# A fused adaLN block with linear attention and a mixture of experts on one core: the attention loop over batches written out

## The chip, the cores and the metric

The kernel runs on one core of one Trainium2 chip. A core has five engines that run their own instruction streams and meet at semaphores: TensorE (PE in the profile, its weight loads PEld), VectorE (DVE), ScalarE (ACT), GpSimd (POOL) and SyncE (SP), which issues the DMAs here. The metric is the device time of one execution in microseconds (us). The kernel before took 540.95 us (median of three runs, 539.57 to 541.61).

## The reference, cut to what matters

```python
mod = (silu(c) @ wmod).reshape(8, 6, 1, -1)          # sa, ca, ga, sb, cb, gb
h = layernorm(x) * (1 + ca) + sa                      # x: 8 batches x 1024 rows x 128
x = x + ga * linear_attention(h)                      # 16 heads of 8
h = layernorm(x) * (1 + cb) + sb
x = x + gb * moe(h)                                   # 8 experts, top 2, one shared

# linear_attention, causal, one row i after the other:
s = s + einsum('bhd,bhm->bhdm', k_i, v_i)
z = z + k_i
out_i = einsum('bhd,bhdm->bhm', q_i, s) / (einsum('bhd,bhd->bh', q_i, z) + 1e-6)
```

with q and k passed through elu + 1. The changed lines belong to the attention and to the two norms around it; the experts follow in a second stage that the change leaves alone.

## The kernel before, in words

The 8192 rows lie in 64 chunks of 128 rows, 8 chunks per batch (`CPB = 8`, `NCH = 64`). The attention is a software pipeline: every engine runs a function `step(b, c)` once per chunk, and inside one step it works on several chunks at different lags (the helper `at(b, c, lag)` gives batch, chunk and number of a lagged chunk). In a step

- PE projects chunk n-1 to q, k, v (lines 461 and 462), transposes q and the attention output (473, 476), forms the running sums of the outer products k v^T in three banks `ps_c` (501, 504), adds the chunk to the state `ps_s` (511), transposes the two normed inputs (`xn` in 489 and 543), makes the router's logits (546), the part of the output that comes from earlier chunks (551, 556) and the output projection (523, 524).
- ACT copies `v_aug` (748), makes `e_qk` (751), the normed inputs `xn` (722, 737), the copies `qT` and `valT` (762, 765), the modulated second norm `h2T_w` and `hi_w` (777, 779), the state's copy `s_full` (785) and the modulated first norm `hT` (799). Once per batch, in step c=0, it also copies the batch's modulation into `mod2` (771) and `mod1` (789); the trace calls both `mod`.
- DVE makes `qk` (935), the numerators `nd` (960), the products `prod` (943), their sum `red` (986), the normed values `val` (977) and the residual (996); in even steps the row statistics (914) and in odd steps their aggregates `agg` (919).
- POOL makes the outer products `kv` (379), the masked state `s_bd` (391), the low part `lo_w` (399) and, in odd steps, the norm factors from `agg`: `ve`, `rstd`, `neg_mean`, `nmr` (354 to 365), which ACT's `xn` waits for.

Step c=2 has no matmul of line 511 and no `s_full` (the chunk is the last of its batch), step c=3 none of line 556 (it is the first).

Batch 0 is written out with Python integers. Batches 1 to 7 run in one hardware loop per engine (`Fori(1, B)`, lines 426, 591, 822 and 1085), in which `b` is a register: the addresses that depend on `b` and the values of the waits are computed by register instructions ahead of the instruction that needs them. The last steps, of batch 8, drain the pipeline and are written out. Where `b` is an integer, a few helpers choose more finely: `pair_cols` leaves out the statistics of chunks past the end, and `stat_before` counts them.

The order of work on each engine is the order of the code. SP's stores of the second norm follow `h2w_free`, four steps at a time.

Of the kernel before, what the change touches and what calls it, by code (L numbers as in the profile page):

```python
# [36 lines left out]
def adaln_block(nc, x_in, wq, bq, wk, bk, wv, bv, wo, bo, gate_w, lb_bias, eg_w, eu_w, ed_w,  # L37
                sg_w, su_w, sd_w, cond, wmod, out):
    B, S, D = x_in.shape
    E, I, _ = eg_w.shape  # L40
    NCH = B * S // P
# [4 lines left out]
    with ExitStack() as ctx:  # L46
# [6 lines left out]
        def sem(name):  # L53
            return ctx.enter_context(nc.semaphore(name))
# [138 lines left out]
        x_loaded = [sem(f"x_loaded{b}") for b in range(B)]  # L193
# [56 lines left out]
        def stat_before(pair):  # L250

            if isinstance(pair, int):
                return sum(2 if p < 4 or p > NCH // 2 else 4 for p in range(pair))
            return 4 * pair - 8

        def logits_apart(b, c):
# [78 lines left out]
        def _(pool):  # L335
# [31 lines left out]

            def step(b, c):
                _, c2, n2 = at(b, c, 2)
                if not isinstance(n2, int) or 0 <= n2 < NCH:  # L370

# [51 lines left out]

            for c in range(CPB):
                step(0, c)
            with pool.Fori(1, B) as b:
                for c in range(CPB):
                    step(b, c)
            for c in range(CPB):
# [10 lines left out]
        def _(pe):  # L440
# [13 lines left out]
            def step(b, c):  # L454

                _, c1, r = at(b, c, 1)
                if valid(r):
                    pe.wait_ge(s["hT_done"], r + 1)
# [4 lines left out]
                        .then_inc(s["qkv_done"], 1)  # L463

                _, c3, q = at(b, c, 3)
                _, c5, v = at(b, c, 5)
                if valid(q):
                    pe.wait_ge(s["elu_done"], q + 1)
# [118 lines left out]
            for c in range(3, CPB):  # L587
                if c == 5:
                    pe.wait_ge(gabo_moved, 48)
                step(0, c)  # L590
            with pe.Fori(1, B) as b:
                for c in range(CPB):
                    step(b, c)
            for c in range(CPB):
# [104 lines left out]
        def _(act):  # L699
# [40 lines left out]
            def step(b, c):  # L740

                _, c1, r = at(b, c, 1)
                if valid(r):
                    act.wait_ge(s["qkv_done"], r + 1)
# [7 lines left out]
                if not isinstance(b, int) or b > 0:  # L752
                    xn1(b, c)

                _, c3, q = at(b, c, 3)
                b5, c5, v = at(b, c, 5)
                if valid(v):
# [61 lines left out]
            A(dw[:, 0:UNITS - 1, :].rearrange("p u d -> p (u d)"), ps_c[2][:], ACT.Copy).then_inc(s["setup_act"], 1)  # L819
            for c in range(2, CPB):  # L820
                step(0, c)
            with act.Fori(1, B) as b:
                for c in range(CPB):
                    step(b, c)
            def exp_of(part):
# [73 lines left out]
        def _(dve):  # L899
# [21 lines left out]
            def step(b, c):  # L921
# [28 lines left out]
                if prev_pairs:  # L950

                    lo, hi = pair_cols(b, c - 1)
                    pair = b * 4 + (c - 1) // 2 + 1
                    dve.wait_ge(s["stat_done"], stat_before(pair) + hi - lo)

                    wait_count(dve, "ln_done", pair - 1)
# [40 lines left out]
                if pairs:  # L997

                    lo, hi = pair_cols(b, c)
                    pair = b * 4 + c // 2 + 1  # L1000
                    dve.wait_ge(s["agg_done"], stat_before(pair))
                    if lo == 0:
                        statistics((0, 1), (ts(no + 2, P), ts(no + 3, P)))
                    if hi == 4:
                        dve.wait_ge(s["x1_done"], no - 4)
                        statistics((2, 3), (bass.ds(no * P - 6 * P, P), bass.ds(no * P - 5 * P, P)))
                    if isinstance(b, int) and b == B:
                        dve.wait_ge(s["stat_done"], stat_before(pair) + hi - lo)
                        dve.wait_ge(s["ln_done"], pair - 1)
                        mean_var((c // 2 + 1) % 2, lo, hi)  # L1010
# [24 lines left out]
            for c in range(CPB):  # L1035
# [44 lines left out]
                if c == 6:  # L1080
                    dve.wait_ge(x_loaded[1], 16)
                step(0, c)
            for b in range(2, B):
                dve.wait_ge(x_loaded[b], 16)
            with dve.Fori(1, B) as b:
                for c in range(CPB):
                    step(b, c)


# [182 lines left out]
```

## Time and profile before

| | before |
|---|---|
| median of 3 runs | 540.95 us |
| the profiled execution, its own time | 540.34 us |
| its span, first to last instruction | 538.6 us |
| PE busy | 496.6 us (92%), 2511 instructions |
| PE's weight loads | 364.0 us (68%) |
| DVE busy | 438.8 us (81%) |
| ACT busy | 336.3 us (62%) |
| POOL busy | 241.9 us (45%) |
| granted TensorE clock, mean | 0.976 |

The span holds a setup of some 25 us, the attention to about 300 us, its drain and the router to about 345 us, and the experts after that. Register, branch and semaphore instructions are not counted as busy; they appear in the chain of waits and as idle time that ends by "issue". Matmuls are pipelined and their ends modelled, so the weight loads show best when PE begins something.

### The profile page before, as it was taken

The numbers are of one execution on the slowest core, as the hardware profiler recorded it, in microseconds if no ns is written. First come the engines' busy times: TensorE is split into PE (matmuls) and PEld (weight loads), VectorE is DVE, ScalarE is ACT, GpSimd is POOL, SyncE is SP. The second block draws the span as 40 slices with busy tenths as digits, with TensorE's granted clock in tenths as the row PEclk, the third lists the DMA queues.
The fourth block names the chain that finished last, engine by engine and source line by source line (L and its number), as shares of the span: only waits on it lengthen the run. The fifth ranks groups of instructions, "written<-read, shape, count | busy, mean of one in ns | idle before, by whom it ended". The sixth has DMA issues, their size and how long they took to land.

```text
span 538.6 us, 11684 instructions
## 1 busy us (share of the span) xinstructions
PE 496.6 (92%) x2511; PEld 364.0 (68%) x2527; DVE 438.8 (81%) x1119; ACT 336.3 (62%) x929; POOL 241.9 (45%) x349
## 2 busy tenths in 40 slices
PE   2799999999999999999999946699999999999996
PEld 1567677776776777767777634477777777777774
DVE  5889999999999999999999997766666566666664
ACT  1445677777777777777767645265656655665653
POOL 4676787887777878887778832000000000000000
PEclk9999999999999999999999986799999999999999
DMA  7900011101110111011101111000000010100001
GB/s 206 229 2 2 1 41 39 39 0 39 39 39 0 39 39 39 0 39 39 39 0 39 40 41 39 1 19 20 21 19 19 19 38 1 39 19 19 19 21 39
DMA packets 24888, 18.65 MB, mean 35 GB/s; under 512 B 2315, under 2 KB 20646, under 8 KB 24870
## 3 DMA queue, kind: packets, MB, share of 16 engines
q1 hardware_dynamic: 24870, 18.44, 10.9%
q8 instruction: 7, 0.11, 0.1%
q14 instruction: 11, 0.09, 0.1%
HBM read 5.85 MB, written 4.19 MB: 19 GB/s over the span
## 4 chain that ended last, share of the span: by engine, by line
PE 76%; issue 7%; POOL 6%; ACT 4%; DVE 4%; DMA 1%; POOLq 0%; ACTq 0%; SPq 0%; DVEq 0%
PE ps_c L501 15%; PE ps_a L462 7%; POOL kv L379 4%; PE ps_a L461 3%; PE ps_i L556 2%; PE ps_i L524 2%; PE ps_q L609 2%; PE ps_i L609 2%; PE ps_s L639 2%; PE ps_s L511 2%; PE ps_c L504 2%; PE ps_c L639 2%; PE ps_t L609 2%; PE ps_q L610 2%; PE ps_t L611 2%
## 5 line engine op out<-in xcount | busy, mean ns | idle before, releaser
L501 PE MATMUL ps_c<-kv,tri 128*128 128x384 f32 (+1 forms) x384 | 128.1, 454 | 0.0
L379 POOL TENSOR_TENSOR kv<-qk,v_aug 128x1024 f32<-128x1024 f32 x64 | 126.1, 1971 | 3.6 <-DVE qk L935 3.6
L943 DVE TENSOR_TENSOR prod<-ps_c,qk 128x384 f32<-128x384 f32 x192 | 99.3, 545 | 0.7 <-PE ps_c L501 0.5
L1190 DVE TENSOR_TENSOR hid_lo<-hid,hid_hi 128x512 fp32r<-128x512 f32 x78 | 54.1, 693 | 44.7 <-ACT hid_hi L847 43.6
L986 DVE TENSOR_REDUCE red<-prod 128x144 f32<-128x1152 f32 x64 | 85.4, 1334 | 0.0
L501 PEld LDWEIGHTS ps_c<-kv,tri 128*128 128x128 f32 x384 | 64.1, 192 | 30.2 <-issue 11.4
L847 ACT ACTIVATE hid_hi<-hid 128x512 fp32r<-128x512 f32 x80 | 50.7, 633 | 47.8 <-DVE hid L1176 44.6
L462 PE MATMUL ps_a<-w_qkv,hT 128*128 128x384 f32 x128 | 53.1, 497 | 0.0
L737 ACT ACTIVATE xn<-x_all,nmr,rstd 128x128 f32 (+1 forms) x64 | 31.7, 495 | 24.1 <-POOL nmr L365 24.1
L748 ACT ACTIVATE v_aug<-ps_a 128x128 f32<-128x128 f32 x64 | 24.8, 388 | 27.8 <-PE ps_a L462 27.7
L1176 DVE TENSOR_TENSOR hid<-silu_g,ps_i 128x512 f32<-128x512 f32 x40 | 27.4, 686 | 17.0 <-PE ps_i L611 16.3
L360 POOL TENSOR_TENSOR rstd<-ve,half_m 128x4 f32<-128x4 f32 (+1 forms) x36 | 34.6, 961 | 7.4 <-POOL ve L354 6.7
L391 POOL TENSOR_TENSOR s_bd<-s_full,head_mask 128x144 f32<-128x144 f32 x56 | 27.5, 490 | 21.2 <-ACT s_full L785 21.2
L799 ACT ACTIVATE hT<-ps_t,mod 128x128 f32<-128x128 f32 x64 | 29.4, 460 | 11.9 <-PE ps_t L546 8.0
L935 DVE SCALAR_TENSOR_TENSOR qk<-e_qk,ps_a 128x256 f32<-128x256 f32 x64 | 26.7, 417 | 11.2 <-ACT e_qk L751 9.3
L1176 DVE TENSOR_TENSOR hid<-silu_g,ps_q 128x512 f32<-128x512 f32 x40 | 27.5, 687 | 10.2 <-PE ps_q L611 9.5
L842 ACT ACTIVATE silu_g<-ps_a 128x512 f32<-128x512 f32 x40 | 24.0, 600 | 16.2 <-PE ps_a L625 11.5
L785 ACT ACTIVATE s_full<-ps_s 128x144 f32<-128x144 f32 x56 | 16.4, 292 | 28.2 <-PE ps_s L511 28.2
L722 ACT ACTIVATE xn<-x_all,nmr,rstd 128x128 f32 (+1 forms) x64 | 31.7, 495 | 2.7 <-POOL nmr L365 1.9
L777 ACT ACTIVATE h2T_w<-ps_t,mod 128x128 f32<-128x128 f32 x64 | 30.4, 474 | 3.9 <-PE ps_t L489 2.6
L399 POOL TENSOR_TENSOR lo_w<-h2T_w,hi_w 128x128 fp32r<-128x128 f32 x64 | 29.2, 456 | 6.7 <-ACT hi_w L779 6.7
L914 DVE BATCH_NORM_STATS2 st<-x_all 128x6 f32 (+1 forms) x130 | 28.5, 282 | 4.1 <-DMA x_all<-in_L_attn_x_dram 3.8
(224 smaller groups left out, 1277.3 us busy)
## 6 DMA issues: line engine op xcount, KB each, us to landing
x_all<-in_L_attn_x_dram SPq DMA_DIRECT2D x8, 512.0 KB, 6.9
h_hi<-hi_w SPq DMA_DIRECT2D x16, 256.0 KB, 2.3
h_lo<-lo_w SPq DMA_DIRECT2D x16, 256.0 KB, 2.4
out_dram<-x_all SPq DMA_DIRECT2D x16, 256.0 KB, 2.3
wmod_sb<-in_L_wmod_dram SPq DMA_DIRECT2D x1, 384.0 KB
raw_g<-L_ffn_expert_gate_w_dram SPq DMA_DIRECT2D x1, 256.0 KB
raw_u<-n_L_ffn_expert_up_w_dram SPq DMA_DIRECT2D x1, 256.0 KB
raw_d<-L_ffn_expert_down_w_dram SPq DMA_DIRECT2D x1, 256.0 KB
```

Source lines behind the costliest of these rows:

```text
L360: nc.gpsimd.tensor_tensor(rstd[:, par, lo:hi], ve[:, lo:hi], half_m[:, lo:hi], ALU.pow)\
L379: nc.gpsimd.tensor_tensor(kv[:, c2 % 2, :].rearrange("p (m h d) -> p m h d", h=HEADS, m=HD), k_b.broadcast_to(shape), v_b.broadcast_to(shape),
L462: mm(ps_a[:, 0:3 * P], hT[:, c1 % 2, :], w_qkv[:], start=False, stop=True)\
L501: last = mm(ps_c[k][:, 0:w], tri[:], kv[:, c3 % 2, k * BANKW:k * BANKW + w], start=True, stop=True)
L609: mm(out_ps, w_hi, x_hi, start=start, stop=False, skip_group_check=True)
L722: A(xn[:, c % 2, :], x_all[:, ts(a, P)], ACT.Identity, bias=nmr[:, par, col:col + 1], scale=rstd[:, par, col:col + 1]).then_inc(s["xn_done ...
L737: A(xn2[:, j, :], x_all[:, bass.ds((2 * b * CPB + 2 * (c - 7)) * (P // 2), P)], ACT.Identity, bias=nmr[:, par, 2 + j:3 + j], scale=rstd[:, ...
L847: A(hid_hi[:, j % 2, :], hid[:, j % 2, :], ACT.Copy).then_inc(s["hi_done"], 1)
L943: V.tensor_tensor(prod[:, cols].rearrange("p (m x) -> p m x", x=P), ps_c[k][:, 0:BANKW].rearrange("p (m x) -> p m x", x=P), qk[:, c3 % 4, ...
L986: V.tensor_reduce(red[:], prod[:].rearrange("p (r d) -> p r d", d=HD), AX_X, ALU.add)\
L1176: V.tensor_tensor(hid[:, j % 2, :], silu_g[:, j % 2, :], ps_u[j % 2][:], ALU.mult)\
L1190: V.tensor_tensor(hid_lo[:, j % 2, :], hid[:, j % 2, :], hid_hi[:, j % 2, :].bitcast(F32), ALU.subtract).then_inc(s["lo_done"], 1)
```

## The change

The four hardware loops over the batches 1 to 7 become Python loops, so `b` is an integer in them. The addresses and the values of the waits are constants, and helpers that asked whether `b` is an integer take their other branch. VectorE's six waits for the loads of batches 2 to 7, which stood ahead of its loop, move into step c=6 of the batch before each. `stat_before` counts two statistics less for the one pair that now leaves out the chunks past the end (batch 7, step c=6).

```diff
             if isinstance(pair, int):
-                return sum(2 if p < 4 or p > NCH // 2 else 4 for p in range(pair))
+                return sum(2 if p < 4 or p >= NCH // 2 else 4 for p in range(pair))
             return 4 * pair - 8
...
-            with pool.Fori(1, B) as b:
+            for b in range(1, B):
                 for c in range(CPB):
                     step(b, c)
...
-            with pe.Fori(1, B) as b:
+            for b in range(1, B):
                 for c in range(CPB):
                     step(b, c)
...
-            with act.Fori(1, B) as b:
+            for b in range(1, B):
                 for c in range(CPB):
                     step(b, c)
...
-            for b in range(2, B):
-                dve.wait_ge(x_loaded[b], 16)
-            with dve.Fori(1, B) as b:
+            for b in range(1, B):
                 for c in range(CPB):
+                    if c == 6 and b < B - 1:
+                        dve.wait_ge(x_loaded[b + 1], 16)
                     step(b, c)
```

ACT where batch 1 begins, step c=0, before (`REGISTER_ALU` and `ISA` are register instructions; the names in brackets are the semaphores waited for):

```order
L822 UNCONDITIONAL_BRANCH
L822 ISA
L271 ISA [waits qkv_done]
L271 REGISTER_ALU [waits ktv_done]
L748 ACTIVATE v_aug<-ps_a 128x16x8 [waits kv_done]
L271 REGISTER_ALU
L751 ACTIVATE e_qk<-ps_a,neg 128x256 [waits elu_done]
L719 ISA
L271 ISA [waits ln_done]
L722 ISA [waits xnT_done]
L722 ACTIVATE xn<-x_all,nmr,rstd 128x128
```

The same place now:

```order
L748 ACTIVATE v_aug<-ps_a 128x16x8 [waits kv_done,ktv_done,qkv_done]
L751 ACTIVATE e_qk<-ps_a,neg 128x256 [waits elu_done]
L722 ACTIVATE xn<-x_all,nmr,rstd 128x128 [waits xnT_done,ln_done]
L762 ACTIVATE qT<-ps_q 128x128 [waits inter_done,qT_ps,valT_ps]
L765 ACTIVATE valT<-ps_q 128x128 [waits y_done]
```

No activation moves against another; the register instructions between them are gone, and the waits stand with the activations.

POOL in step c=1 of the loop, where it makes the norm factors, before:

```order
L379 TENSOR_TENSOR kv<-qk,v_aug 128x1024 [waits C_done]
L352 ISA
L354 TENSOR_TENSOR ve<-agg,eps 128x4 [waits ln_done,agg_done]
L356 REGISTER_ALU
L271 ISA [waits ve_done]
L271 REGISTER_ALU [waits xn_done]
L360 TENSOR_TENSOR rstd<-ve,half_m 128x4 [waits xn2_done]
L362 TENSOR_TENSOR neg_mean<-agg,minus 128x4
```

And now:

```order
L379 TENSOR_TENSOR kv<-qk,v_aug 128x1024 [waits C_done,v_done,elu_done]
L354 TENSOR_TENSOR ve<-agg,eps 128x4 [waits ln_done,agg_done]
L360 TENSOR_TENSOR rstd<-ve,half_m 128x4 [waits xn_done,ve_done]
L362 TENSOR_TENSOR neg_mean<-agg,minus 128x4
L365 TENSOR_TENSOR nmr<-neg_mean,rstd 128x4 [waits rstd_done]
```

Again the work is the same and in the same order, without the four register instructions. PE and DVE change in the same way; SP does not change.

## Rows read from the trace of the kernel before

**Rows 1.** Busy time by engine, first pass of the loop and second pass.
```profile
core 0: us, PE busy (x) PEld busy (x) DVE busy (x) ACT busy (x) POOL busy (x), PEclk, DMA share, GB/s
51.22:87.56 36.34, 35.27 (x198) 25.82 (x197) 34.66 (x105) 26.35 (x90) 28.28 (x40) 1.00 0.08 30
87.56:123.68 36.12, 35.28 (x199) 25.81 (x197) 34.67 (x105) 26.36 (x90) 28.28 (x40) 1.00 0.08 29
```

**Rows 2.** Timeline of PE's weight loads: first load of each step.
```profile
164.77 0.10 PEld L461 LDWEIGHTS ps_a<-bias_parts,ones_b 128*128 128x128 bf16 x1 [0.17 <-ACT hT L799]
...
169.24 0.10 PEld L461 LDWEIGHTS ps_a<-bias_parts,ones_b 128*128 128x128 bf16 x1 [0.17 <-ACT hT L799]
...
173.66 0.10 PEld L461 LDWEIGHTS ps_a<-bias_parts,ones_b 128*128 128x128 bf16 x1 [0.46 <-ACT hT L799]
...
178.09 0.10 PEld L461 LDWEIGHTS ps_a<-bias_parts,ones_b 128*128 128x128 bf16 x1 [0.17 <-ACT hT L799]
...
186.94 0.10 PEld L461 LDWEIGHTS ps_a<-bias_parts,ones_b 128*128 128x128 bf16 x1 [0.17 <-ACT hT L799]
...
191.52 0.10 PEld L461 LDWEIGHTS ps_a<-bias_parts,ones_b 128*128 128x128 bf16 x1 [0.33 <-issue]
...
196.46 0.10 PEld L461 LDWEIGHTS ps_a<-bias_parts,ones_b 128*128 128x128 bf16 x1 [0.23 <-ACT hT L799]
```

**Rows 3.** Chain of waits, 190.9 to 196.5: start us, us, what.
```profile
191.39 0.17 issue
...
194.08 0.10 ACT mod L771
...
194.70 0.46 ACT hi_w L779
...
195.80 0.29 PE ps_i L556 x2
```

**Rows 4.** Chain of waits, 168 to 169.
```profile
168.03 0.10 issue
```

**Rows 5.** Timeline, norm factors in the loop, step c=1.
```profile
199.17 0.37 DVE L919 BATCH_NORM_AGGREGATE agg<-st 128x2 f32<-128x6 f32 x4
...
200.06 1.01 POOL L360 TENSOR_TENSOR rstd<-ve,half_m 128x4 f32<-128x4 f32 x1 [0.24 <-POOL ve L354]
...
201.66 0.50 ACT L737 ACTIVATE xn<-x_all,nmr,rstd 128x128 f32 x1 [0.76 <-POOL nmr L365]
```

**Rows 6.** Timeline, the same with constants, batch 0, step c=7.
```profile
45.16 0.38 DVE L919 BATCH_NORM_AGGREGATE agg<-st 128x2 f32<-128x6 f32 x4
...
45.90 1.01 POOL L360 TENSOR_TENSOR rstd<-ve,half_m 128x4 f32<-128x4 f32 x1
...
47.39 0.50 ACT L737 ACTIVATE xn<-x_all,nmr,rstd 128x128 f32<-128x128 f32 x1 [0.85 <-POOL nmr L365]
```

**Rows 7.** Chain of waits, 172 to 174.1, step c=3.
```profile
172.50 0.26 PE ps_s L511 x2
...
172.78 0.27 ACT s_full L785
...
173.15 0.47 ACT hT L799
```

**Rows 8.** Timeline of ACT with constants, batch 0, step c=6.
```profile
41.77 0.29 ACT L785 ACTIVATE s_full<-ps_s 128x144 f32<-128x144 f32 x1 [1.43 <-PE ps_s L511]
41.96 0.46 ACT L799 ACTIVATE hT<-ps_t,mod 128x128 f32<-128x128 f32 x1
```

**Rows 9.** PE's instructions of the loop's own line.
```profile
L591 PEldq COMPARE_BRANCH  x7: 83/215/238, 82.3 to 299.1; - x7
```

**Rows 10.** Instruction packets, 51 to 88 (none from 88 to 300): packets, MB, share.
```profile
q8 instruction: 2, 0.03, 0.3%
q14 instruction: 3, 0.02, 0.3%
```

**Rows 11.** Page, part 6: a store of 256 KB, issue to landing.
```profile
h_hi<-hi_w SPq DMA_DIRECT2D x16, 256.0 KB, 2.3
```

## The prediction

> **What bounds the kernel now.** I read the page's busy table first, then the busy time by stretches of the loop that goes, then PE's timeline and the chain of waits in one batch, and last the register instructions and the instruction packets. Only the attention of batches 1 to 7 changes, some 250 us of the span. One batch there takes 36.12 us, in which PE is busy for 35.28 us and DVE for 34.67 us [rows 1]; the clock column says 1.00, so TensorE has its upper level, 2.4 GHz, all through. Two engines are nearly full, and neither ACT nor POOL is; what can be won is the time in which PE does not work, not the length of ACT's or POOL's lists.
>
> PE's busy time is modelled, so I take its pace from the first weight load of each step [rows 2]. A full step takes 4.42 to 4.43 us (178.09 to 186.94 is two of them, 8.85). That is PE's own floor: all such steps have the same length although the other engines' lists differ from step to step. The eight steps of a batch, from the second to the last row and on, are: c=2 4.47, c=3 4.42, c=4 4.43, c=5 and c=6 8.85 together, c=7 4.58, c=0 4.94, and c=1 like a full step, which sums to 36.12. Against the floor three things stand out. Step c=7 is 0.16 too long and c=0 is 0.52 too long. Step c=2 lacks the state's matmul, 0.26 [rows 7], and is still no shorter than a full one, so it loses 0.30 (4.47 - (4.42 - 0.26), rounded). Step c=3 lacks the matmul with `s_bd`, 0.29 [rows 3], and is no shorter either: it loses 0.29. Together that is 1.27 us per batch, the most that anything done to waits can give while PE's work stays: 7 x 1.27 = 8.9 us.
>
> **The change part by part.** The matmuls, activations and vector instructions stay as they are and in their order on every engine. What goes: in each of seven batches the loop's own instructions on four engines, and the register instructions that make wait values and addresses, which stand between an engine's real instructions and, where the wait is on a computed value, can't be done with ahead of it. I price each of the four losses by what of it is such an instruction.
>
> Step c=7 into c=0, 0.16. The chain has 0.17 us of "issue" on PE there, after the last matmul of the step and before the first of the next, waiting for no other engine [rows 3]. In it lie PE's branch, its longest piece with 0.215 us in the median [rows 9], and the register work for `hT_done` behind it. All of it goes: 0.16. The first entry into the loop has register work in the same place, so I count seven.
>
> Step c=0, 0.52. The chain leaves PE for ACT: `qT`, `valT`, `mod`, `h2T_w`, `hi_w`, and back to PE's transpose. The copy of the modulation is real work and stays. From the start of `mod`'s share at 194.08 to the start of `hi_w` at 194.70 are 0.62 us [rows 3], in which `mod`, the wait for it, one wait computed in a register and `h2T_w` lie. Where the same pair of activations follows one another without a computed wait, as `s_full` and `hT` with constants, they start 0.19 apart [rows 8] where the loop has 0.37 [rows 7]. This step has two such places on the chain, ahead of `v_aug` (behind ACT's own branch) and ahead of `h2T_w`, and a third ahead of `hT`. If each gave the whole 0.18, the loss would be gone; if only one did, 0.18 would come back. Since the wait for `mod2_done` itself stays, and then PE's own work becomes the limit again, I take half of the loss, 0.27.
>
> Step c=2, 0.30. PE waits for ACT's `hi_w` (0.10 of issue [rows 4], and then a transpose whose 0.11 or so of cost is not overlapped). ACT's list up to `hi_w` is back to back there and begins late, because `xn` ahead of it waited for POOL's norm factors. That chain is one I can see both ways. In the loop, from the end of `agg` (199.17 + 0.37 = 199.54) to the start of `xn` (201.66) are 2.12 us [rows 5]. In batch 0, with constants, they are 45.54 to 47.39, 1.85 us [rows 6]. Between `agg`'s end and `rstd`'s start, 0.52 become 0.36. The chain gets 0.27 shorter; I take 0.27 of the 0.30.
>
> Step c=3, 0.29. PE waits for `hT`, which follows `s_full` on ACT, which follows the state's matmul. `s_full` to `hT` starts are 0.37 apart in the loop [rows 7] and 0.19 with constants [rows 8]. I take 0.18.
>
> The sum is 0.16 + 0.27 + 0.27 + 0.18 = 0.88 us per batch. It supposes that DVE keeps up. DVE has 36.12 - 34.67 = 1.45 us to spare per batch, and 0.57 after the change; that is 0.07 per step, and DVE's load is uneven (statistics in even steps, aggregates in odd ones), so part of what PE wins will be lost waiting for it. Some comes back, since DVE's waits for `e_qk` lose their register work too. Between 0.88 and the branch alone, 0.16, I take 0.75, near the upper end, because three of the four terms rest on pairs of rows that show the same instructions with and without registers. 7 x 0.75 = 5.2 us.
>
> The two statistics and two aggregates that go in batch 7 lie on DVE beside PE's work; I price them at nothing (with the cover gone they would give some tenths of a us, once). DVE's waits for the loads of batches 2 to 7 are met already where they stand now, ahead of its loop, so they can't cost anything later.
>
> What the change adds is code. Each engine's stream gets six more copies of its loop body, and they have to be fetched. In the first pass five packets of instructions arrive, and in the passes after it none [rows 10]. The first pass is such a copy: everything in it is fetched for the first time. It takes 36.34 us against 36.12 in the second [rows 1]. If all of that difference were fetching, six more copies would cost 1.3 us; I take zero, because the first pass also differs in how it is entered, and keep 1.3 for the range.
>
> The Trainium skill, Runtime: NRT & Kernel Launch, section Instruction fetch mechanics, says that the sequencer streams straight code ahead of need and that a taken branch to a page outside its window stalls for a transfer. The trace has no instruction packet in passes two to seven, so no back edge here pays that stall, and by this rule alone neither kernel stalls and the fetches change nothing.
>
> The profiled execution took 540.34 us with a span of 538.6. 540.34 - 5.2 = 535.1. The median of the runs shown, 540.95, is 0.1% above that execution, within their own spread; I forecast 535.2.
>
> **The rivals.** *Only the branch counts.* The register instructions run beside matmuls and cost nothing on the path, or DVE takes over at once: 7 x 0.16 = 1.1 us, 539.8 against the median. For it: PE's full steps are at their floor with all the register work in them, and DVE is 96% busy. Against it: steps c=0, c=2 and c=3 are off the floor, through chains on ACT and POOL in which that work stands in line. Chance 0.15. The Trainium skill, Advanced Engine Details and Errata, section Control Flow Timing, gives some 108 ns for a compare-and-branch; the row here has 215 ns on PE. By the page's figure six taken branches would give an estimated 0.65 us, which belongs to this rival too.
>
> *All the lost time comes back.* 7 x 1.27 = 8.9 us, 532.0. DVE would then have 0.2 us to spare per batch. Chance 0.10 for a gain of 7 us or more.
>
> *Fetching the written-out code stalls an engine.* Six more copies at five packets each are 30 fetches. PE's are two per copy, so 12. A late one would hold PE for up to the time of a transfer, at most about the 2.3 us of a 256 KB store from issue to landing [rows 11]. All 12 late would be 27.6 - 5.2, 563.4. It decides from four late ones on (9.2 - 5.2 = 4.0 us slower, 545.0). Against it stands the first pass, in which five packets cost at most 0.22 us in all. Chance 0.07.
>
> *The change doesn't do what it says* can be left out: no register instruction stands in the new code of the loops.
>
> **How the numbers follow.** My forecast, 2.7 to 7 us of gain, has a chance of 0.68, the full return 0.10, the branch alone or a gain below 2.7 us 0.15, fetch stalls 0.07. No change can be told from a difference within 0.5%, 2.7 us, so 538.2 to 543.7 is the same. Faster: 0.68 + 0.10 = 0.78. The branch alone gives "same", and so does a small part of the fetch case: 0.15. Slower: 0.07. The range reaches from the full return, 532.0, to the branch alone at about 539.2 (1.1 us off the median less the runs' own scatter).
>
> **What would show it.** In the changed profile the first weight loads of the steps (line 461) should be 4.42 apart in c=1 and in c=4 to c=7, about 4.67 in c=0, 4.2 in c=2 and 4.24 in c=3; a batch should take 35.2 to 35.4 us. From `agg`'s end to `xn` there should be 1.85 us, from `s_full` to `hT` 0.19. Instruction packets should appear all through 88 to 300 us. If steps that are at the floor now get longer, DVE has become the bound, and if single steps of a batch show PE idle by "issue" for a us or more near an instruction packet, the fetch rival is right. I would be wrong in kind if the losses in c=2 and c=3 stayed while the register instructions are gone.

## The result, and the profile after it

The changed kernel takes 528.84 us (median of 4 runs, 527.74 to 529.10) where the kernel before, run beside it, takes 541.16 (539.57 to 541.61). The ratio is 0.9771, with a 95% interval of 0.9755 to 0.9787: 12.3 us faster. The forecast was 5.2 us and a time of 535.2; the result lies below the range of 532.0 to 539.2. The direction was right, the size was wrong by more than two times.

The page of the changed kernel, its busy line, its instruction queues and the chain's shares:

```profile
PE 489.9 (93%) x2511; PEld 364.4 (69%) x2527; DVE 435.6 (83%) x1115; ACT 333.1 (63%) x929; POOL 242.3 (46%) x349
...
q8 instruction: 18, 0.29, 0.2%
q14 instruction: 28, 0.22, 0.1%
...
POOL 39%; PE 38%; issue 16%; DVE 3%; ACT 1%; DMA 1%; POOLq 1%; SPq 0%; DVEq 0%; ACTq 0%
```

The second pass, which answers to [rows 1], by engine (columns as there):

```profile
85.31:119.71 34.40, 34.26 (x199) 25.80 (x197) 34.34 (x105) 25.96 (x90) 28.38 (x40) 1.00 0.09 33
```

A batch takes 34.40 us against 36.12. PE's busy time fell from 35.28 to 34.26 with the same matmuls, and DVE's from 34.67 to 34.34 with the same vector work. The granted clock is 1.00 in both. So part of what the busy column called work was waiting: the column can't serve as a floor. The chain's new share of POOL, 39% (6% before), can't be read as a new bound either: no run took work from POOL, and the matmul records further down show TensorE with next to no room of its own in the full steps.

The first weight load of each step, steps c=3 to c=6 of one batch, answering to [rows 2]:

```profile
162.94 0.10 PEld L461 LDWEIGHTS ps_a<-bias_parts,ones_b 128*128 128x128 bf16 x1
...
167.23 0.10 PEld L461 LDWEIGHTS ps_a<-bias_parts,ones_b 128*128 128x128 bf16 x1 [0.33 <-ACT hT L799]
...
171.52 0.10 PEld L461 LDWEIGHTS ps_a<-bias_parts,ones_b 128*128 128x128 bf16 x1
...
175.81 0.10 PEld L461 LDWEIGHTS ps_a<-bias_parts,ones_b 128*128 128x128 bf16 x1
```

A full step takes 4.29 us, not the 4.42 that the prediction called PE's floor. From the first to the last projection of batches 1 to 7 it is 253.0 us before (46.76 to 299.76) and 240.95 after (46.63 to 287.58), 12.05 us less: nearly all of the gain is here.

To see where, I cut every step at two events: the start of the first matmul with the logits (L546) and the start of `hT` on ACT. A step is then L461 to L546, L546 to `hT`, and `hT` to the next L461. Worked out from the start times in the two traces, batch 4, in us:

| step | before: L461-L546, L546-hT, hT-L461, sum | after |
|---|---|---|
| c=0 | 3.912, 0.513, 0.512, 4.94 | 3.594, 0.374, 0.508, 4.48 |
| c=1 | 3.454, 0.459, 0.510, 4.42 | 3.454, 0.325, 0.508, 4.29 |
| c=2 | 3.499, 0.458, 0.511, 4.47 | 3.360, 0.325, 0.510, 4.19 |
| c=3, c=5, c=6 | 3.454, 0.459, 0.510, 4.42 | 3.454, 0.325, 0.509, 4.29 |
| c=4 | 3.467, 0.458, 0.512, 4.44 | 3.454, 0.325, 0.512, 4.29 |
| c=7 | 3.454, 0.458, 0.670, 4.58 | 3.453, 0.325, 0.509, 4.29 |

L546 to `hT` falls by 0.134 in all eight steps (0.139 in c=0), 1.07 us a batch. The rest: c=0 another 0.32, c=7 0.16 behind `hT`, c=2 0.14, c=4 0.01; c=1 nothing more. The sum is 1.70 us, and the two passes differ by 1.72.

### The profile page after: what moved, and what is told of

Read it like the earlier page. It is cut to its first block, busy times and chain, and to the rows that moved or that the text cites. A ratio compares the mean times of both kernels' runs of the same rounds, so it can differ in the third digit from the quotient of the medians.

```text
span 526.0 us, 10230 instructions
## 1 busy us (share of the span) xinstructions
PE 489.9 (93%) x2511; PEld 364.4 (69%) x2527; DVE 435.6 (83%) x1115; ACT 333.1 (63%) x929; POOL 242.3 (46%) x349
## 3 DMA queue, kind: packets, MB, share of 16 engines
HBM read 5.85 MB, written 4.19 MB: 19 GB/s over the span
## 4 chain that ended last, share of the span: by engine, by line
POOL 39%; PE 38%; issue 16%; DVE 3%; ACT 1%; DMA 1%; POOLq 1%; SPq 0%; DVEq 0%; ACTq 0%
POOL kv L379 23%; POOL rstd L360 6%; POOL lo_w L399 5%; PE ps_q L609 2%; PE ps_i L609 2%; PE ps_s L639 2%; PE ps_c L639 2%; PE ps_t L609 2%; PE ps_q L610 2%; PE ps_t L611 2%; PE ps_t L610 2%; PE ps_s L642 2%; PE ps_q L611 2%; PE ps_c L642 2%; PE ps_s L640 2%
## 5 line engine op out<-in xcount | busy, mean ns | idle before, releaser
L737 ACT ACTIVATE xn<-x_all,nmr,rstd 128x128 f32<-128x128 f32 x64 | 31.4, 491 | 20.1 <-POOL nmr L365 20.1
L842 ACT ACTIVATE silu_g<-ps_a 128x512 f32<-128x512 f32 x40 | 23.9, 599 | 16.3 <-PE ps_a L625 11.6
L722 ACT ACTIVATE xn<-x_all,nmr,rstd 128x128 f32<-128x128 f32 x64 | 31.5, 491 | 2.7 <-POOL nmr L365 1.9
L799 ACT ACTIVATE hT<-ps_t,mod 128x128 f32<-128x128 f32 x64 | 29.3, 458 | 5.3 <-PE ps_t L546 4.4
L914 DVE BATCH_NORM_STATS2 st<-x_all 128x6 f32<-128x128 f32 x128 | 28.1, 278 | 4.1 <-DMA x_all<-in_L_attn_x_dram 3.6
L779 ACT ACTIVATE hi_w<-ps_t,mod 128x128 fp32r<-128x128 f32 x64 | 30.4, 476 | 0.0
```

The lines of the kernel that those rows point to most:

```text
L722: A(xn[:, c % 2, :], x_all[:, ts(a, P)], ACT.Identity, bias=nmr[:, par, col:col + 1], scale=rstd[:, par, col:col + 1]).then_inc(s["xn_done ...
```

## What holds a step: a ring through two engines

TensorE's next projection needs `hT`; ACT makes `hT` when the transpose L543 and the logits matmul L546 are done (both write its PSUM bank); L546 comes when TensorE has worked from its projection down to it. (An `hT` that ignores L546 in the same bank was not tried.) This ring closes once a step. A second condition stands inside it: the transpose L543 waits in the code for ACT's `hi_w`, which reads the same bank. In the full steps of the kernels before and after, `hi_w` comes early enough (2.60 behind L461 in both, and L461 to L546 is the same 3.454); in c=0, in c=2, and where `hi_w` is late in c=4, it sets L546 instead. The timeline of the kernel before, then of the kernel after, one full step's end each (start us, us, engine, line; the L461 that follows `hT` stands at 173.66 in [rows 2] and at 171.52 above):

```profile
172.69 0.29 PE L546 MATMUL ps_t<-rwT,h2T_w 128*128 128x8 f32 x2
172.78 0.29 ACT L785 ACTIVATE s_full<-ps_s 128x144 f32<-128x144 f32 x1 [0.46 <-PE ps_s L511]
173.15 0.46 ACT L799 ACTIVATE hT<-ps_t,mod 128x128 f32<-128x128 f32 x1
```

```profile
170.68 0.29 PE L546 MATMUL ps_t<-rwT,h2T_w 128*128 128x8 f32 x2
170.77 0.29 ACT L785 ACTIVATE s_full<-ps_s 128x144 f32<-128x144 f32 x1 [0.47 <-PE ps_s L511]
171.00 0.46 ACT L799 ACTIVATE hT<-ps_t,mod 128x128 f32<-128x128 f32 x1
```

From L546 to `hT` is 0.46 before and 0.32 after, with the same instructions in view. What changed isn't in these rows, since register and semaphore instructions are no busy time. The trace's records of ACT's queue show them (start us, length ns, instruction, source line, what it waits for), before and after:

```
before  172.779 292 ACTIVATE 785 s_full    waits ktv_done
        173.010  35 ALU_OP   797           waits logits_ps
        173.083  17 EVENT_SEMAPHORE 271    waits qkv_done
        173.147 460 ACTIVATE 799 hT        waits xnT_done
after   170.771 291 ACTIVATE 785 s_full    waits ktv_done
        170.777 107 EVENT_SEMAPHORE 271    waits qkv_done, xnT_done
        171.005 462 ACTIVATE 799 hT        waits logits_ps
```

Before, the wait that is met last, `logits_ps`, hangs on a register instruction; that instruction, a wait on a computed value and then `hT` follow each other behind it, 0.137 us from 173.010 to 173.147. After, the same wait hangs on `hT` itself and everything else lies ahead of it. That the register work costs a full step its 0.13 because of where it stands, behind the wait of the ring that is met last, is what the runs below test.

## The experiments

Each changes the kernel before or the kernel after in the lines shown, and is given as a ratio to the kernel before run beside it.

**One engine at a time.** ACT alone with constants, then PE, DVE and POOL alone, and all but ACT. Where DVE or POOL is changed here, batch 7 keeps the statistics of the chunks past the end:

```
-            with act.Fori(1, B) as b:          (e1; pe, dve, pool in e2, e3, e4;
+            for b in range(1, B):               the three together in e6)
```

> Only ScalarE's loop is written out; the three other engines keep theirs. Theory A (a full step's 4.42 us was no floor of TensorE but a ring: state matmul L511 -> s_full -> register work -> hT -> next projection L461): the ring loses its 0.18 us, full steps shrink to about 4.29, c=3 by 0.18, c=0 by 0.2 to 0.3; a batch takes 34.9 to 35.2 us and the kernel gains 6.5 to 8.5 us (533 to 535). Theory B (VectorE or TensorE set the pace, and register work on all engines adds up evenly): about a quarter of the whole gain, 3 us (538), and full steps of 4.38 or so.

> Only TensorE's loop is written out. Theory A: just the back edge's 0.16 us per batch, 1.1 us in all (540), full steps stay at 4.42. Theory B: 3 us or more (538), since TensorE is the busiest engine.

> Only VectorE's loop is written out (batch 7 keeps the statistics of the chunks past the end). Theory A: VectorE has 1.4 us to spare per batch in the loop version, so 0 to 1 us (540 to 541). Theory B (VectorE set the pace): 3 us or more (538).

> Only GpSimd's loop is written out (batch 7 keeps the statistics of the chunks past the end). Theory A: agg to rstd shrinks by 0.16 us in odd steps; only step c=2 waits for that chain, so 0.1 to 0.2 us per batch, about 1 us (540). Theory B: 3 us (538).

> TensorE, VectorE and GpSimd are written out, ScalarE keeps its loop (batch 7 keeps the statistics of the chunks past the end). Theory A: the ring through s_full and hT stays, full steps stay at 4.42 us; the back edge on TensorE (1.1 us), GpSimd's chain (1 us) and some of c=0 come back: 537 to 539. Theory B: three quarters of the gain, 532.

Measured: ACT alone 532.22 us, 0.9836 (0.9813 to 0.9859), a little more gain than the ring theory expected. PE alone 0.9995 (0.9978 to 1.0013), DVE alone 0.9989 (0.9975 to 1.0003), POOL alone 0.9982 (0.9965 to 0.9998), the three together 0.9961 (0.9943 to 0.9980). First loads of c=4, c=5 and of c=6, c=7 with ACT alone, then of c=4 and c=5 with all but ACT:

```profile
168.78 0.10 PEld L461 LDWEIGHTS ps_a<-bias_parts,ones_b 128*128 128x128 bf16 x1 [0.33 <-ACT hT L799]
...
173.24 0.10 PEld L461 LDWEIGHTS ps_a<-bias_parts,ones_b 128*128 128x128 bf16 x1
...
177.53 0.10 PEld L461 LDWEIGHTS ps_a<-bias_parts,ones_b 128*128 128x128 bf16 x1
...
181.82 0.10 PEld L461 LDWEIGHTS ps_a<-bias_parts,ones_b 128*128 128x128 bf16 x1
```

```profile
172.47 0.10 PEld L461 LDWEIGHTS ps_a<-bias_parts,ones_b 128*128 128x128 bf16 x1 [0.46 <-ACT hT L799]
...
176.88 0.10 PEld L461 LDWEIGHTS ps_a<-bias_parts,ones_b 128*128 128x128 bf16 x1 [0.17 <-ACT hT L799]
```

With ACT alone the full steps are 4.29 long (173.24 to 177.53), with all others 4.42 (172.47 to 176.88). L546 to `hT` is 0.325 in e1 and 0.458 in e2, e3, e4 and e6; the step goes with it each time. ACT's instructions give 8.8 of the 12.3 us (540.98 to 532.22), the three other engines together 1.7 (540.47 to 538.74); the remaining 1.8 come only when both are changed. `hT` to L461 at the back edge is 0.67 wherever PE loops over single batches and 0.51 wherever it doesn't, which is c=7's 0.16 and PE's alone; in PE's own run it lies within the noise of the time. c=4 is 4.46 with ACT alone, with L461 to L546 at 3.63, and 4.29 only with all engines changed. The trace of e1 shows why:

```profile
169.70 0.49 ACT L737 ACTIVATE xn<-x_all,nmr,rstd 128x128 f32<-128x128 f32 x1 [0.90 <-POOL nmr L365]
```

This `xn` starts 0.92 behind the step's L461, against 0.63 in the changed kernel; everything that ACT does behind it, to `hi_w`, is as much later, and L543 waits for `hi_w`. Of the 0.28 or so, 0.13 are there when `agg` starts on DVE and 0.16 arise from `agg` to `xn` (2.01 against 1.85), on POOL's way.

**How many batches.** `e5_loop_of_one` loops over batches 1 to 6 and writes out batch 7; `e5_loop_of_three` loops twice over a body of three batches.

```
-            with act.Fori(1, B) as b:                 (loop of one, each engine alike)
+            with act.Fori(1, B - 1) as b:
                 for c in range(CPB):
                     step(b, c)
+            for c in range(CPB):
+                step(B - 1, c)
...
-            with act.Fori(1, B) as b:                 (loop of three, batch 7 written out as above)
-                for c in range(CPB):
-                    step(b, c)
+            with act.Fori(0, 2) as b:
+                for k in range(3):
+                    for c in range(CPB):
+                        step(b * 3 + 1 + k, c)
```

> Control for the next: the loops run over batches 1 to 6 (five back edges on each engine), batch 7 is written out. By the result of the whole change, one batch of seven with constants gives 1.7 us: 539.5.

> The loops run twice over bodies of three batches, all addresses and waits still from registers, batch 7 written out: one back edge per engine in place of five. If the back edge costs what step c=7 and half of c=0 lost (0.16 to 0.4 us), this is 0.6 to 1.7 us faster than the control; if back edges are the main cost of the loop (1.7 us each), 7 us faster; if only the register work counts, the same.

Measured: loop of one 538.78, 0.9966 (0.9951 to 0.9981). Its loop batches take 36.07 us and the one written out 34.38, so the gain belongs to each batch by itself (time as expected within 0.7 us). Loop of three 540.82, 1.0009 (0.9990 to 1.0029), slower than the loop of one where as fast or faster was expected: most batches take 35.7 to 36.0, but the one behind its single back edge takes 39.85. By stretches, batches 3, 4 and 5:

```profile
119.54:155.55 36.01, 35.28 (x197) 25.83 (x196) 34.98 (x107) 26.16 (x90) 28.68 (x41) 1.00 0.08 31
155.55:195.40 39.85, 36.92 (x197) 26.70 (x198) 34.49 (x105) 26.29 (x89) 28.17 (x39) 0.96 0.07 28
195.40:231.08 35.68, 35.25 (x197) 25.79 (x197) 34.45 (x104) 26.37 (x90) 28.10 (x39) 1.00 0.08 30
```

The first loads around the back edge, in the timeline:

```profile
155.55 0.10 PEld L464 LDWEIGHTS ps_a<-bias_parts,ones_b 128*128 128x128 bf16 x1 [0.38 <-issue]
...
162.78 0.10 PEld L464 LDWEIGHTS ps_a<-bias_parts,ones_b 128*128 128x128 bf16 x1 [0.22 <-ACT hT L805]
...
168.88 0.10 PEld L464 LDWEIGHTS ps_a<-bias_parts,ones_b 128*128 128x128 bf16 x1 [0.17 <-ACT hT L805]
```

Its c=0 takes 7.23 and its c=1 6.10 instead of 4.94 and 4.42, about 4 us in all, and five instruction packets arrive between 152 and 170 us. A body of one batch loops without a packet [rows 10], and straight code for seven batches brings 30 between 88 and 300 us without such a stall. That fits the rule of the Trainium skill, Runtime: NRT & Kernel Launch, section Instruction fetch mechanics, which the prediction weighed: straight code streams, a taken branch to a page no longer held stalls. Which engine stalled first was not separated.

**DVE, 96% busy.** The sum over 1152 columns cut to 576 of them, in the kernel before (e7) and after (e8); the other half of the sums is left out, and `red` is filled with ones at the start:

```
-  V.tensor_reduce(red[:], prod[:].rearrange(...), AX_X, ALU.add)
+  V.tensor_reduce(red[:, 0:72], prod[:, 0:576].rearrange(...), AX_X, ALU.add)
```

> The kernel before with VectorE's sum over 576 of the 1152 columns of prod: some 0.6 us less VectorE work per step, 4.8 us per batch (the other half of the sums is left out of the computation). If VectorE sets the pace in the loop version, tens of us faster; if the ring through ScalarE does (theory A), full steps of TensorE stay at 4.42 and the kernel gains under 2 us in the attention.

> The changed kernel with VectorE's sum over 576 of the 1152 columns of prod (the other half of the sums is left out of the computation), 4.8 us less VectorE work per batch. If VectorE is the new bound (34.34 of 34.40 us busy), the batch falls to TensorE's own length: full steps of 4.28 us, two shorter ones of 4.0 to 4.2 and c=0 with the modulation, about 33.9 to 34.1 us per batch, 525 to 526 in all. If the changed kernel is held by TensorE already, no change (528.8).

Measured: 540.79, 1.0011 (0.9995 to 1.0028), and 529.0, 0.9774 (0.9741 to 0.9807), both as with the whole sum. One batch of e8:

```profile
85.31:119.71 34.40, 34.26 (x198) 25.82 (x197) 30.35 (x105) 26.07 (x90) 28.36 (x39) 1.00 0.08 32
```

DVE does 4.0 us less in a batch, and the batch is as long as before. At 34.34 busy of 34.40 DVE still isn't the bound.

**Dose.** All three change the kernel after: four more waits, all met long ago, ahead of `hT` (e9), and a copy of 128x2 elements on ACT between `s_full` and `hT` (f4) or behind the logits copy (f5):

```
+                    for _ in range(4 if a >= CPB else 0):            (e9, ahead of hT)
+                        act.wait_ge(s["mod1_done"], 1)
+                if valid(a) and a >= CPB:                            (f4; f5 behind the logits)
+                    A(spare[:, a, :], minus_1[:, 0:2], ACT.Copy)
```

> The changed kernel with up to four further waits on ScalarE, met long before, between s_full and hT in every step of batches 1 to 7. Theory A: if they lengthen the gap from s_full to hT from 0.19 us to some 0.35 us, the ring is back and full steps of TensorE return to 4.42 us: 4 to 7 us slower than the changed kernel (533 to 536). Theory B: ScalarE is 63% busy, no change (528.8).

> The changed kernel with one more ScalarE copy of 128x2 elements between s_full and hT, in batches 1 to 7 (nothing reads what it writes). ScalarE is busy 63% of the span, so by its amount of work the copy costs nothing. Ring theory: hT starts later by what the copy takes, 0.10 to 0.17 us going by the 128x8 copy L803 of 0.17 us, less the little by which hT is held by L546 anyway; every step of the seven batches becomes longer by the same amount, 4.36 to 4.45 us, 56 steps, time 533 to 538. Rival (TensorE's own floor of 4.29 us): steps unchanged, time 528.5 to 530.

> The changed kernel with the same extra 128x2 copy on ScalarE as in f4, in batches 1 to 7, but issued behind hT and the logits copy, so off the ring. Corrected ring theory: f4's copy delayed hT by 0.046 us and lengthened the steps by 0.04 us; here L546 to hT stays 0.325 us, steps stay at 4.29 us and the time at 528.5 to 530. Rival (ScalarE's amount of work counts, wherever it lies): steps grow as in f4, 4.33 us, time 531 to 532.

Measured: e9 530.70, 0.9807 (0.9775 to 0.9840); f4 531.14, 0.9802 (0.9781 to 0.9824); f5 528.93, 0.9779 (0.9751 to 0.9808). e9 and f4 fell below what the ring theory expected (533 and more); f5 came as expected. e9's waits moved `hT` by only 0.010 us and the steps became 4.30. But they did not stand behind the wait met last: in the program that ran, `hT` itself still waits for `logits_ps`, and the four waits came out as two more semaphore instructions ahead of it. ACT's queue in e9, a full step (columns as above):

```
175.646 291 ACTIVATE 785 s_full    waits ktv_done
175.653  38 EVENT_SEMAPHORE 800    waits mod1_done, mod1_done
175.730  38 EVENT_SEMAPHORE 800    waits mod1_done, qkv_done
175.806  38 EVENT_SEMAPHORE 800    waits mod1_done, xnT_done
175.891 459 ACTIVATE 801 hT        waits logits_ps
```

So e9 shows that waits ahead of the one that `hT` carries cost almost nothing; it gives no price for waits behind it. (Two further steps of e9 are 0.28 longer, with ACT standing between two of these semaphore instructions; the records show no reason.) In f4 the copy starts 0.19 behind `s_full` and `hT` 0.10 behind the copy:

```profile
174.44 0.29 PE L547 MATMUL ps_t<-rwT,h2T_w 128*128 128x8 f32 x2
174.54 0.29 ACT L786 ACTIVATE s_full<-ps_s 128x144 f32<-128x144 f32 x1 [0.47 <-PE ps_s L512]
174.72 0.20 ACT L790 ACTIVATE spare<-minus 128x2 f32<-128x2 f32 x1
174.82 0.45 ACT L802 ACTIVATE hT<-ps_t,mod 128x128 f32<-128x128 f32 x1
```

L546 (here L547) to `hT` is 0.371, 0.046 more, and the full steps are 4.33, 0.04 more. The same copy off the ring (f5) leaves 0.325 and 4.29. For this copy it is the place that counts. In time the two runs' intervals overlap; it is the step lengths that tell them apart.

**Which edge of the ring.** My first theory said `s_full` to `hT`. Exchanging the two on ACT, in the changed kernel (f1) and in the kernel before (f2):

```
-                    A(s_full[:], ps_s[:, 0:FV], ACT.Copy)...     (with its waits: from ahead of hT ...)
+                    A(s_full[:], ps_s[:, 0:FV], ACT.Copy)...     (... to behind hT)
```

> The changed kernel with two operations of ScalarE exchanged: hT (L799, which the next projection waits for) is issued ahead of s_full (L785). Ring theory: a step's length is set by the path state matmul L511, s_full, hT, next projection L461. In the changed kernel hT starts 0.23 us after s_full, and L546, whose end hT also waits for, ends about 0.2 us after s_full has started, so hT is held by L546 either way: the steps stay at 4.29 us or lose up to 0.05 us, time 526 to 529.5. Rival (ScalarE's instruction count or its other work sets the step, not this path): also 529. What would speak against the ring: a gain of more than 5 us, or steps that become longer.

> The kernel before, registers and loop kept, with the same exchange alone: hT ahead of s_full. No instruction is added or taken away. Ring theory: the address and wait work that stood between s_full and hT (hT starts 0.37 us after s_full) leaves the path; hT is then held by L546 only, as in the changed kernel, so the regular steps fall from 4.42 us to 4.25 to 4.32 us and a batch from 36.1 to about 35.2 us: seven batches give 5 to 7 us, time 534 to 537. Rival (the register work matters by its amount on ScalarE, or the steps of 4.42 us are TensorE's own floor, as the prediction had it): no change, 540 to 541.5.

Measured: f1 529.61, 0.9778 (0.9758 to 0.9797), f2 540.98, 0.9989 (0.9975 to 1.0002). The gain of 5 to 7 us expected of f2 did not come, and the theory in that form fell. The timeline of f2:

```profile
172.46 0.29 PE L546 MATMUL ps_t<-rwT,h2T_w 128*128 128x8 f32 x2
...
172.92 0.46 ACT L793 ACTIVATE hT<-ps_t,mod 128x128 f32<-128x128 f32 x1 [0.83 <-PE ps_t L546]
...
173.28 0.28 ACT L799 ACTIVATE s_full<-ps_s 128x144 f32<-128x144 f32 x1
```

ACT now idles 0.83 us for L546 and `hT` still starts 0.46 behind it. `s_full` had no part in it; what is left between the two is the register work behind the wait for L546. So the next run moved only that wait, in the kernel before with all its registers:

```
-                if valid(u):
-                    act.wait_ge(s["logits_ps"], u + 1)
                 if valid(a):
                     act.wait_ge(s["xnT_done"], a + 1)
                     wait_count(act, "qkv_done", a - 1)
+                if valid(u):
+                    act.wait_ge(s["logits_ps"], u + 1)
```

> The kernel before, loop and registers kept; on ScalarE the wait for the logits matmul L546 is written behind the two other waits of hT (transpose done, earlier projection done) in place of ahead of them. Corrected ring theory: the ring goes over L546, hT and the next L461, not over s_full, and what it holds is the register work between the last wait that is met and hT. From the first L546 matmul to the start of hT it is 0.458 us in every kernel whose ScalarE runs from registers and 0.325 us in every one with constants. With the wait last, the register work lies under the wait: L546 to hT falls to 0.33 to 0.40 us, the regular steps from 4.42 to 4.29 to 4.36 us, a batch from 36.1 to 35.2 to 35.6 us, time 534 to 538. Rival (it is the amount of register work, or the loop itself): L546 to hT stays 0.458 us, steps 4.42 us, time 540 to 541.5.

Measured: 538.23, 0.9949 (0.9925 to 0.9974): 2.7 us less than the kernel before run beside it, half a per cent, with the whole interval below 1. The time is 0.2 above the range expected and well below the rival's. Its timeline:

```profile
172.29 0.29 PE L546 MATMUL ps_t<-rwT,h2T_w 128*128 128x8 f32 x2
...
172.70 0.46 ACT L800 ACTIVATE hT<-ps_t,mod 128x128 f32<-128x128 f32 x1
...
173.21 0.10 PEld L461 LDWEIGHTS ps_a<-bias_parts,ones_b 128*128 128x128 bf16 x1 [0.41 <-ACT hT L800]
```

L546 to `hT` is 0.407 (just above what was expected), 0.052 less, and the full steps 4.37, 0.05 less. In ACT's queue the register instruction (172.388) now runs under the wait, and a semaphore instruction (172.613) and `hT` (172.698) are left behind it. No instruction was taken away: the same register work, moved ahead of the wait, gives time. That shows the cause, with about two fifths of the dose (0.052 of 0.134). Not all steps gained: c=4 became 4.49, from 4.44, with L461 to L546 at 3.57; as in e1, `hi_w` is late there.

**What bounds the changed kernel.** h1 puts the state matmul L511 behind L543 and L546 on PE, j3 lets L546 write another bank (`ps_q`), so that `hT` waits for L543 alone; both start from the kernel after, with `hT` ahead of `s_full`. j3 also needs PE to wait for `qT` and `valT` ahead of L546, and for the logits copy ahead of the next use of `ps_q`.

```
-   L504, L511, L543, L546, L551, ...                              (h1: order on PE)
+   L504, L543, L546, L511, L551, ...
-                    logits_bank = ps_a if logits_apart(b, c) else ps_t      (j3)
+                    logits_bank = ps_a if logits_apart(b, c) else ps_q
```

> The changed kernel with hT ahead of s_full, and on TensorE the state matmul L511 behind the transpose L543 and the logits matmul L546: hT then waits for neither L511 nor s_full. Ring theory, if TensorE's own work is shorter than 4.29 us: hT comes 0.15 to 0.25 us earlier in every step, steps of 4.05 to 4.15 us, 33 us a batch, time 517 to 523. Rival 1 (4.29 us is TensorE's own floor and the ring only just reaches it): steps stay at 4.25 to 4.32 us, time 526 to 530. Rival 2 (the state copy, now later, makes s_bd and the matmul L556 late): steps longer than 4.35 us, time above 532.

> The changed kernel, hT ahead of s_full as in f1, and the logits matmul L546 writes into ps_q in place of ps_t, so that hT waits for the transpose L543 alone and the logits are waited for behind hT. Corrected ring theory: hT follows L543, which starts 0.11 us ahead of L546, so hT and the next L461 come 0.10 to 0.14 us earlier in every step as long as TensorE has L524 done by then: steps of 4.15 to 4.20 us, 33.4 to 33.7 us a batch, time 522 to 525. Rival (TensorE's own queue ahead of L461, L543 to L524, or DVE has no room left): hT to L461 grows by what hT gains, steps 4.25 to 4.29 us, time 527 to 530.

Measured: h1 537.59, 0.9924 (0.9904 to 0.9944), 8 us slower than f1, where the ring theory expected 517 to 523; j3 527.84, 0.9765 (0.9732 to 0.9798), not to be told from the changed kernel, where it expected 522 to 525. The timelines, h1 and then j3:

```profile
174.70 0.29 PE L542 MATMUL ps_t<-rwT,h2T_w 128*128 128x8 f32 x2
...
175.03 0.46 ACT L793 ACTIVATE hT<-ps_t,mod 128x128 f32<-128x128 f32 x1 [0.61 <-PE ps_t L542]
...
175.75 0.10 PEld L461 LDWEIGHTS ps_a<-bias_parts,ones_b 128*128 128x128 bf16 x1
```

```profile
170.34 0.33 PE L551 MATMUL ps_q<-rwT,h2T_w 128*128 128x8 f32 x2
170.55 0.46 ACT L796 ACTIVATE hT<-ps_t,mod 128x128 f32<-128x128 f32 x1 [0.51 <-PE ps_t L544]
...
171.11 0.10 PEld L461 LDWEIGHTS ps_a<-bias_parts,ones_b 128*128 128x128 bf16 x1
```

In h1 `hT` comes 0.325 behind L546 as before, but L461 0.725 behind `hT` instead of 0.509: the state matmul now stands in PE's own queue between the two, and L461 waits for its turn. Steps are 4.50 (and 4.29 and 4.19 in the two steps of a batch that are not so burdened). And nothing was won ahead of `hT` for it, since L543 then waits for ACT's `hi_w`: the load of L543 starts 0.597 behind the start of `hi_w`, as in step c=2 of the changed kernel, which has no L511 either (0.595), where it is 0.629 in that kernel's full steps. Its line, in the step that ends at 175.75, has the idle time (the row names no engine; the semaphore instruction that waits for `hi_w` ends 0.03 ahead of this load in the trace's records):

```profile
174.54 0.14 PEld L539 LDWEIGHTS ps_t<-ident,xn 128*128 128x128 f32 x1 [0.20 <-issue]
```

In j3 L546 to `hT` is only 0.202, 0.12 less, and a full step is 4.27, only 0.02 less. There TensorE's own queue has taken over. Its matmuls from one step into the next, before, after and in j3 (L524 is L525 in j3; the second of its two matmuls starts 0.165 behind the first):

```profile
182.10 0.44 PE L524 MATMUL ps_i<-wo_ga,valT 128*128 x2
182.52 0.34 PE L461 MATMUL ps_a<-bias_parts,ones_b 128*128 128x384 bf16 x1
```

```profile
171.23 0.44 PE L524 MATMUL ps_i<-wo_ga,valT 128*128 128x128 f32 x2
171.52 0.34 PE L461 MATMUL ps_a<-bias_parts,ones_b 128*128 128x384 bf16 x1
```

```profile
170.94 0.44 PE L525 MATMUL ps_i<-wo_ga,valT 128*128 128x128 f32 x2
171.22 0.33 PE L461 MATMUL ps_a<-bias_parts,ones_b 128*128 128x384 bf16 x1
```

By the records in ns, from the start of the step's last matmul to the start of the next L461 matmul are 0.257 us before, 0.121 after, and 0.112 in j3 and in h1. In the last two the load of L461 starts 0.11 ahead of its matmul, not 0.004 as in the first two: `hT` is there, and L461 waits behind the matmuls ahead of it. (This is also why L461 to L546, counted from the load, reads 3.549 in j3; from matmul to matmul it is 3.44, and 3.45 in the changed kernel.) So the changed kernel's full step of 4.29 is 0.01 to 0.02 us from what PE's matmuls take in this order, some 4.27, and there the ring stops being worth anything.

## Why the prediction was wrong

- **"A full step takes 4.42 to 4.43 us. That is PE's own floor."** This step failed. The floor lies at some 4.27, by j3. The reason given, that all such steps have the same length although the other engines' lists differ, holds for a ring as well as for an engine. The sign against it stood in the rows quoted: the loads at 164.77, 178.09 and 186.94, each the end of a full step, carry `[0.17 <-ACT hT L799]` [rows 2]. PE sat idle 0.17 us in each for a product of ACT, and the page's group for that load has 11.6 us of it, 50 times. It fell to 3.1, and the step lost 0.13 of its 0.17. What held the step was the ring of L546, `hT` and L461, with 0.13 of register work in it. The groups, before and after:

```profile
L461 PEld LDWEIGHTS ps_a<-bias_parts,ones_b 128*128 128x128 bf16 x64 | 6.1, 96 | 19.0 <-ACT hT L799 11.6 <-issue 7.0
```

```profile
L461 PEld LDWEIGHTS ps_a<-bias_parts,ones_b 128*128 128x128 bf16 x64 | 6.1, 95 | 10.0 <-issue 4.3 <-ACT hT L799 3.1
```

- **"1.27 us per batch, the most that anything done to waits can give."** It rests on the same floor. With 0.134 more in every step the losses come to 1.27 + 8 x 0.134 = 2.3 us; 1.72 came.
- **Terms.** c=7 into c=0: 0.16 was right, and it is PE's loop instructions, as said (seven times: six back edges and the entry, where step c=7 of batch 0 fell from 4.29 to 4.12); 0.13 of the ring came on top. c=0: 0.27 forecast, 0.46 came, 0.32 of it in the part that was priced by half (`hi_w` starts 3.18 behind L461 before and 2.86 after, so the path over ACT was right) and 0.14 of the ring. c=2: 0.27 forecast and measured, and the agreement is luck: 0.14 came from an earlier `hi_w` (2.74 behind L461 before, 2.60 after) and 0.13 from the ring, which the prediction did not have. The chain behind the first half did what was said: from the end of `agg` (166.01) to `xn` (167.86) it is 1.85 us, as forecast from [rows 6]:

```profile
165.64 0.37 DVE L919 BATCH_NORM_AGGREGATE agg<-st 128x2 f32<-128x6 f32 x4
...
166.37 1.01 POOL L360 TENSOR_TENSOR rstd<-ve,half_m 128x4 f32<-128x4 f32 x1
...
167.86 0.49 ACT L737 ACTIVATE xn<-x_all,nmr,rstd 128x128 f32<-128x128 f32 x1 [0.62 <-POOL nmr L365]
```

- c=3: 0.18 forecast, 0.13 came, and for another reason. I read that `hT` follows `s_full`; f2 shows that it follows L546. That c=3 is as long as a full step without its matmul L556 was the second sign: L556 lies behind L546 and off the ring, so leaving it out shortens nothing, and it makes L461's idle time 0.46 instead of 0.17. An engine at its floor would have had a shorter step there.
- c=1, c=4, c=5, c=6: priced at nothing, because of the floor, 0.13 each (c=4 0.15), 0.55 us a batch or 3.8 us in all; with c=7's 0.13 it is 4.8 of the 12.3.
- **"It supposes that DVE keeps up"**, the cut from 0.88 to 0.75: no cut was due. e7 and e8 show that taking work from DVE gains nothing, neither where it is 96% busy nor at 99.8%.
- **Fetching.** Thirty packets were forecast and 30 came between 88 and 300 us. The first pass, 50.96 to 85.31, took 34.35 us and the second 34.40, and the later ones 34.40: no stall. That rival was rightly small. The rival "only the branch" is refuted by e1 and e2.

## What to carry to other kernels

When steps of unlike content have the same length, look for a ring before calling it an engine's floor: name the event that starts the next step and follow it back through the other engine. A short idle mark in front of the same instruction in every step, however small, times the number of steps, is what can be had. In a loop over registers, write last the wait that is met last, and let the address and wait arithmetic stand ahead of it: here one wait moved gave 0.05 us in a full step with the same instructions. Look at the order in the program that runs, too: e9's waits did not stand where the source had them. A busy share near 100% proved no bound here, on PE at 98% (35.28 of 36.12) and on DVE at 96% and 99.8%, so test it by taking work away, and look at the distance between the last matmul of a step and the first of the next.

## What was not expected of the hardware

- A register instruction and a wait on a computed value on ACT behind the met wait cost 0.134 us together. Their length in the records is 35 and 17 ns; most of it is the distance between them: 0.07 from the one to the other and 0.06 to `hT`. In j1 a single semaphore instruction of 38 ns behind the met wait still stands 0.085 ahead of `hT`.
- An ACT copy of 128x2 elements moved what follows by 0.05 us although its record is 0.20 us long: its successor starts 0.10 behind its start, and `hT` starts 0.23 behind the start of `s_full`, which is 0.29 long.
- One back edge over a body of three batches cost about 4 us, where six back edges over a body of one cost 0.16 us each on PE.
